# Who issues the loads of the adjacency chunks: SyncE alone, or SyncE and ScalarE in turn

**Profile.** One profiled execution on the slowest core, in us unless ns is written; L12 is line 12 of the kernel. 1 busy time (PEld: TensorE's weight loads), 2 busy tenths in 40 slices (PEclk: granted clock), 3 DMA queues, 4 the chain that ended last, 5 costly groups with the idle time before them and its releaser, 6 DMA issues.

```text
span 4037.4 us, 49351 instructions
## 1 busy us (share of the span) xinstructions
PE 3795.3 (94%) x18114; PEld 2848.1 (71%) x18114; DVE 3084.8 (76%) x2660; ACT 2468.3 (61%) x2852; POOL 1715.7 (42%) x1316
## 2 busy tenths in 40 slices
PE   6888999999999999999999999999999997888887
PEld 5677788888888888777765666666666664666665
DVE  5776777666666665788869888888888887888887
ACT  5766666666665555667755666666666664555554
POOL 3444444444333333000012555655555554766554
PEclk8999999999999999999999999999999998999999
DMA  9999999999999999888850333333333332899997
GB/s 318 379 365 355 373 363 371 353 341 343 328 323 320 317 310 298 316 326 335 337 218 17 117 117 117 116 119 114 106 115 106 116 106 94 300 330 325 335 334 266
DMA packets 350368, 1033.49 MB, mean 256 GB/s; under 512 B 28176, under 2 KB 80272, under 8 KB 299952
## 3 DMA queue, kind: packets, MB, share of 16 engines
q1 hardware_dynamic: 268208, 745.08, 55.1%
q10 hardware_dynamic: 73728, 268.47, 16.8%
q0 software_dynamic: 8192, 16.79, 1.2%
HBM read 732.63 MB, written 297.60 MB: 255 GB/s over the span
## 4 chain that ended last, share of the span: by engine, by line
PE 64%; DMA 16%; DVE 11%; ACT 4%; issue 2%; POOL 1%; SPq 1%; ACTq 0%; DVEq 0%; POOLq 0%
DMA a_nat<-at_scratch 9%; PE t_ps L993 9%; PE acc L1007 9%; PE acc L1009 8%; PE acc L1008 8%; PE t_ps L1100 7%; DVE a_lo L757 6%; PE t_ps L1102 5%; PE t_ps L1101 5%; PE t_ps L1108 5%; DMA a_nat<-in_adj_dram 4%; ACT a_hi L581 3%; DMA at_scratch<-a_t 3%; PE x_ps L1017 3%; PE x_ps L1015 3%; PE x_ps L1016 3%
## 5 line engine op out<-in xcount | busy, mean ns | idle before, releaser
L581 ACT ACTIVATE a_hi<-a_nat 128x1024 fp32r<-128x1024 f32 x784 | 818.5, 1058 | 491.3 <-DMA a_nat<-at_scratch 252.3
L1007 PE MATMUL acc<-a_hi,v_hi 128*128 128x512 f32 x2208 | 946.5, 429 | 108.7 <-DVE a_lo L757 80.0
L757 DVE TENSOR_TENSOR a_lo<-t_ps,a_hi 128x1024 fp32r<-128x1024 f32 x512 | 625.1, 1223 | 544.4 <-ACT a_hi L581 543.3
L441 POOL TENSOR_TENSOR fold<-a_nat 128x1024 f32<-128x1024 f32 x256 | 617.9, 2414 | 976.0 <-DVE rparts L763 952.0
L587 ACT ACTIVATE a_t<-t_ps 128x1024 f32<-128x1024 f32 x512 | 526.2, 1028 | 578.6 <-PE t_ps L993 413.0
L1009 PE MATMUL acc<-a_lo,v_hi 128*128 128x512 f32 x2208 | 874.3, 396 | 0.0
L1008 PE MATMUL acc<-a_hi,v_lo 128*128 128x512 f32 x2208 | 869.7, 394 | 0.0
L757 DVE TENSOR_TENSOR a_lo<-a_nat,a_hi 128x1024 fp32r<-128x1024 f32 x586 | 712.0, 1222 | 150.1 <-ACT a_hi L581 144.4
L698 ACT ACTIVATE sc<-t_ps 128x1024 f32<-128x1024 f32 x512 | 525.7, 1028 | 417.2 <-PE t_ps L1108 403.2
L952 DVE MAX8 rparts<-sc 128x8 f32<-128x8192 f32 x64 | 556.3, 8693 | 208.9 <-ACT sc L698 208.9
L504 POOL TENSOR_TENSOR a_lo<-a_nat,a_hi 128x1024 fp32r<-128x1024 f32 x198 | 473.1, 2390 | 479.8 <-ACT a_hi L581 479.7
(11 more groups left out here) (97 smaller groups left out, 3880.3 us busy)
## 6 DMA issues: line engine op xcount, KB each, us to landing
a_nat<-at_scratch SPq DMA_DIRECT2D x392, 1024.0 KB
a_nat<-in_adj_dram SPq DMA_DIRECT2D x256, 1024.0 KB
at_scratch<-a_t ACTq DMA_DIRECT2D x512, 512.0 KB, 7.0
u_scratch<-u_sb SPq DMA_DIRECT2D x63, 256.0 KB, 2.1
y<-u_scratch SPq DMA_DIRECT2D x32, 256.0 KB, 2.7
term<-in_x_dram SPq DMA_DIRECT2D x16, 256.0 KB, 11.6
x_scratch<-y SPq DMA_DIRECT2D x16, 256.0 KB, 10.0
term<-x_scratch SPq DMA_DIRECT2D x64, 64.0 KB, 1.8
```

Source lines behind the costliest of these rows:

```text
L441: nc.gpsimd.tensor_tensor(fold[k % 2][:, :, :], a_nat[k % SLOTS][:, :, 0:IB // 2], a_nat[k % SLOTS][:, :, IB // 2:IB], ALU.add).then_inc(f ...
L581: nc.scalar.activation(a_hi[split_of[g]][:, :, :], src, ACT.Copy).then_inc(hi_done, 1)
L757: nc.vector.tensor_tensor(a_lo[split_of[g]][:, :, :], src, a_hi[split_of[g]][:, :, :], ALU.subtract).then_inc(lo_done, 1)
L1007: nc.tensor.matmul(into[:, :], hi[:, j, :], a, start=start, stop=False)
```

**Old kernel.**

| what | value |
|---|---|
| median of 3 runs | 4039.06 us (4024.26 to 4049.73) |
| the profiled execution's own time | 4039.22 us |
| its span in the trace | 4037.4 us |
| busy in the span: TensorE, VectorE, ScalarE, GpSimd | 94%, 76%, 61%, 42% |
| 1700 to 2000 us (pass 1): TensorE, VectorE, ScalarE busy | 285.87, 253.90, 211.13 us of 300 |
| the same: DMA share, rate | 0.89, 332 GB/s |
| 3480 to 4000 us (pass 2): TensorE, VectorE, ScalarE busy | 455.37, 442.88, 286.94 us of 520 |
| the same: DMA share, rate | 0.92, 332 GB/s |
| one `a_hi` from `a_nat`, one `a_lo` from `a_nat` (mean) | 1058, 1222 ns |
| granted clock over the span | 0.989 |

**Computes.**

```python
# layer 0
A_prime = 0.5 * adj; diagonal += 0.5
h = relu((inv_deg[:, None] * A_prime @ x) @ W.T + b)
x = layernorm(x + h)
# layer 1
z = leaky_relu(lap_mul(adj, x) @ W1 + b1, 0.1)      # lap_mul: d * (A @ (d * x)), d = rowsum ** -0.5
S = exp(-dist(z, z) / 2), kept for the 4 nearest only
x = layernorm(x + lap_mul(S + adj, x) @ W2 + b2)
```

**Patch.** The odd chunks of passes 1 and 2, where the chunk three before is of the same pass, are loaded by a DMA that ScalarE issues, with its own waits on the slot's two `a_lo`. The call stands in ScalarE's loop behind `evac_hi(g + 2)`, that is the first half of chunk g/2 + 1, and loads chunk g/2 + 2. SyncE leaves those loads out.

```diff
+    by_act = [ph in (1, 2) and k % 2 == 1 and chunks[k - SLOTS][0] == ph for k, (ph, _, _) in enumerate(chunks)]
...
-                if k + SLOTS < CH1:
+                if k + SLOTS < CH1 and not by_act[k + SLOTS]:
                     load_a(k + SLOTS)
...
-            load_a(CHE + SLOTS)
+            if not by_act[CHE + SLOTS]:
+                load_a(CHE + SLOTS)
             save_v3_tile(NT - 2)
-            load_a(CHE + SLOTS + 1)
-            load_a(CHE + SLOTS + 2)
+            if not by_act[CHE + SLOTS + 1]:
+                load_a(CHE + SLOTS + 1)
+            if not by_act[CHE + SLOTS + 2]:
+                load_a(CHE + SLOTS + 2)
...
-                if CHE + 3 <= k and k + SLOTS < len(chunks):
+                if CHE + 3 <= k and k + SLOTS < len(chunks) and not by_act[k + SLOTS]:
                     load_a(k + SLOTS)
...
+            def load_a(g):
+                k = g // 2 + 2
+                if g % 2 == 0 and k < len(chunks) and by_act[k]:
+                    act.wait_ge(*lo_is_done(g - 2))
+                    act.wait_ge(*lo_is_done(g - 1))
+                    act.dma_start(a_nat[k % SLOTS][:, :, :],
+                                  at_dram[chunks[k][1] * NB + chunks[k][2]]).then_inc(a_in[k % SLOTS], 16)
...
                 if g + 2 < G1:
                     evac_hi(g + 2)
+                if g < G1:
+                    load_a(g)
...
                 if g + 2 < G2:
                     evac_hi(g + 2)
+                load_a(g)
```

**Predicted.** The prediction took passes 1 and 2 to run close to their transfers. Pairs of 8.8 us, against 6.45 and 7.43, add 155 and 110 us to 4039: 4304 us, predicted as 4300, range 4150 to 4460.

**After the run.** The edit cost 5.7% of the run time.

| | median us | against the kernel before |
|---|---|---|
| before | 4039.61 (4024.26 to 4049.73) | |
| after | 4273.43 (4260.97 to 4278.58) | 1.0574, 95% interval 1.0543 to 1.0606 |

A forecast was written before the change was run, and what follows sets the result against it.

The forecast's parts named there:

- Issued late, in pairs, with idle DMA engines between: Passes 1 and 2: ScalarE's load goes out 0.1 us after an a_hi starts, SyncE's about 1.2 us after; DMA idles between pairs.
- All of it on the path: Passes 1 and 2: the added 155 us and 110 us all lengthen the kernel, 4039 + 265 = 4304 us.
- The length of a pair: Two chunk loads in passes 1 and 2 take 8.8 us, against 6.45 and 7.43 us before.
- the landing of load k: ScalarE's load in a pair runs alone 1.2 us, then shares the DMA engines: 2.0 + 1.2 + 3.4 = 6.6 us.
- The side estimate: Passes 1 and 2: if transfers finished in order of issue, the kernel would take near 4150 us.
- The other side: Two queues overlap loads' start cost, removing 90 of 225 us of ScalarE's waits: 3950 us; chance of faster 0.03.

**Why the prediction was right in direction and size, and which of its steps missed.**

The measured outcome: with every odd chunk of passes 1 and 2 (but the first of each) loaded by ScalarE the kernel takes 4273.43 us instead of 4039.61 us. The main cause is the place of the issue in ScalarE's program. It stands behind the first `a_hi` of the chunk before, and that waits for this chunk to land, so ScalarE's load is never queued behind the one in flight. Moving only the issue ahead of that `a_hi`, with ScalarE as issuer and both queues kept, gave 4060.8 us. SyncE alone on one queue, with a wait for the same landing ahead of the odd loads, gave 4230.39 us. The kernel before, measured beside these two, took 4032.9 us.

**Issued late, in pairs, with idle DMA engines between: right.** The prediction said that ScalarE's load goes out 0.1 us after the start of that `a_hi`, and SyncE's about 1.2 us later. In one pair of the timeline these are 0.08 and 0.67 us; two pairs on, SyncE's load follows ScalarE's after 0.99 us (1769.76 and 1770.75 us). The DMA share fell from 0.88 to 0.68 in pass 1 and to 0.76 in pass 2.

**All of it on the path: right.** The loss is 126 us in pass 1 and 93 us in pass 2, none in the search between them. The prediction had 155 and 110. It counted 66 odd loads in pass 1; they are 67, with the 79 of pass 2 the 146 loads of ScalarE in the page after, which is worth 2 us.

**The length of a pair: close, 8.8 us against 8.33 and 8.67, but not by the steps that were given.** A pair is load k by ScalarE and load k+1 by SyncE. The step that failed was the landing of load k: the prediction let it run alone for 1.2 us and then share the DMA engines with load k+1, so that it lands after 6.6 us. ScalarE's loads landed after a median of 4.9 us (4.7 at least) in pass 1, and that is the 2.0 + 2.9 us that the prediction gave a load that is alone. SyncE's, issued 0.7 to 1.0 us later in these pairs, took a median of 6.7 us. The first load is served almost whole before the second. On one queue two neighbouring loads landed after 4.95 and 6.68 us, much the same.

The profile counts 5242 packets for the 36 loads of ScalarE's queue in 300 us, 146 a load, or 9 on each of the 16 DMA engines. The Trainium skill, "DMA: Bandwidth & Descriptors", section "Queues, rings and completion order", states that a DMA engine takes turns between queues but drains a whole packet of about 9 to 17 descriptors from one before it switches. If the profile's packets are the page's descriptors, and the nine of a load form one packet of the page, one load is one turn, and the trace's 4.9 us agrees with that; no run here shows the turns themselves.

**What filled the pair instead.** With load k landed at 4.9 us, two `a_hi` behind it and 0.1 us of issue, a pair would need 7.1 us. The second load of the pair can land later than that: 0.67 + 6.61 = 7.28 us in the timeline, and the pair took 7.45 us. The prediction let the chain run over load k's landing and the two `a_hi` of ScalarE; in that pair it ran over load k+1's. It also left out VectorE. SyncE's load goes out only when its slot's second `a_lo` is done, so the chain of two pairs was: SyncE's load 6.61 us, ScalarE's next load 5.72 us, one `a_hi` 1.07 us, two `a_lo` 2.37 us, and 0.35 us of small steps, up to SyncE's load again. That is 16.12 us, or 8.06 us a pair. What is left up to the means of 8.33 and 8.67 us was not in the sum either: the trace has epilogue work of ScalarE and VectorE in this chain, and `a_hi` that wait for TensorE (32.4 us of the 300). So the sum came near by luck in part: a term that was too long (6.6 for 4.9 us) stood in for the ones that were left out. The side estimate, 4150 us if transfers finished in order, left them out as well and was 120 us short, although the order it assumed is what happened.

**The other side, a second queue that hides the cost of starting a load (3950 us): not seen.** With both queues in use and ScalarE's issue one `a_hi` earlier the kernel was 1.007 times as long as before (1.0048 to 1.0092), not shorter. The Trainium skill, "DMA: Bandwidth & Descriptors", section "Issuing engines are not separate DMA queues", states that DMAs of all issuing engines run on the same 16 DMA engines, and that issuing from several at once saves only the issuing time. The traces agree: one issue takes 0.32 us on SyncE, which waited for its slots for 246.9 of the 300 us from 1700 to 2000 us in the kernel before.

**What stays open.** SyncE with the late wait lost 197 us, ScalarE 234 us. The other 37 us may come from ScalarE's own backlog: its issue also waits for what stands ahead of it, where SyncE's waits for the landing alone. They may come from TensorE's clock, or from the two queues. The 28 us that the earlier issue still costs are open too. No run separates these; together they are the smaller part.

**What to carry to other kernels.**

A load's time of issue is set by everything that stands ahead of it in its engine's program. Before a prefetch moves to a compute engine, find the last wait ahead of it: if that is the landing of the chunk before, the load can no longer be queued behind the one in flight, though a slot is free. With three slots that cost 234 us here. SyncE, the issuer before, waited for slots most of the time (246.9 of 300 us), and a second issuer gave nothing: 1.007 even with the earlier issue.

**What the runs showed of the hardware.**

TensorE's clock was lower in the slower kernel, though no TensorE work changed. In pass 1 the granted clock was 0.99 before and 0.92 after, and TensorE's busy time in the pass rose from 426.93 to 460.58 us. The timeline of after shows one fall: TensorE had waited 1.95 us for an `a_lo`, and soon after it started again the matmuls followed each other every 0.43 us instead of every 0.23 us, up to 1765.5 us; these are about the two levels of 1.2 and 2.4 GHz.

```profile
1761.32 0.47 PE L1023 MATMUL acc<-a_hi,v_hi 128*128 128x512 f32 x1 [1.95 <-DVE a_lo L773]
...
1762.12 0.63 PE L1023 MATMUL acc<-a_hi,v_hi 128*128 128x512 f32 x1
1762.55 0.63 PE L1024 MATMUL acc<-a_hi,v_lo 128*128 128x512 f32 x1
...
1765.50 0.40 PE L1025 MATMUL acc<-a_lo,v_hi 128*128 128x512 f32 x1
1765.74 0.39 PE L1023 MATMUL acc<-a_hi,v_hi 128*128 128x512 f32 x1
```

It is a companion of the loss and not its main cause: with the odd loads issued by SyncE behind the same landing, the clock was 0.97 and 0.95 in the two passes and the kernel still lost 197 us. TensorE was idle there for 107 of 549 us of pass 1, against 112 of 573 us at 0.92 in the kernel after, so the idle time in total does not set the clock; what does is not shown.
